# Both halves of the edge attributes made by Pool alone, with the next load issued ahead of the stores

**Profiler page.** The page is one execution under the profiler, slowest core; times in us unless marked ns, Lnnn a source line. Parts: engine busy times, 40 slices in busy tenths (PEclk is TensorE's granted clock), DMA queues, the critical chain, the costliest instruction groups (busy, mean ns, idle before and its releaser), DMA issues. The chain is left out here.

```text
span 2233.6 us, 46635 instructions
## 1 busy us (share of the span) xinstructions
PE 1932.1 (87%) x18497; PEld 1634.0 (73%) x18497; DVE 1195.1 (54%) x3480; ACT 622.9 (28%) x1791; POOL 792.6 (35%) x742
## 2 busy tenths in 40 slices
PE   4578679898986598999982799999999999999868
PEld 4578655555554465555551799999999999999858
DVE  8934566666664466666665544444444444445435
ACT  6834411111111111111110333333333333334234
POOL 2534177777775577777775000000000000000000
PEclk9899889999998699999996899999999999999979
DMA  3024355555554465555553000000000000000000
GB/s 78 1 81 134 101 146 150 146 153 151 153 154 116 101 157 152 146 159 147 153 148 95 3 2 2 2 2 2 2 2 2 2 2 2 2 2 2 1 3 23
DMA packets 147834, 160.59 MB, mean 72 GB/s; under 512 B 43485, under 2 KB 132792, under 8 KB 147617
## 3 DMA queue, kind: packets, MB, share of 16 engines
q1 hardware_dynamic: 93561, 79.04, 13.3%
q0 software_dynamic: 22128, 34.74, 7.8%
q10 hardware_dynamic: 31928, 43.84, 5.5%
HBM read 101.76 MB, written 55.75 MB: 71 GB/s over the span
## 5 line engine op out<-in xcount | busy, mean ns | idle before, releaser
L1225 POOL DMA_INDIRECT c_gathered<-messages,idx_all x624 | 649.1, 1040 | 190.8 <-issue 182.8
L804 PE MATMUL l_ps<-rows,counts 125*128 125x192 f16 x5625 | 470.9, 247 | 61.1 <-DVE rows L876 55.6
L804 PEld LDWEIGHTS l_ps<-rows,counts 125*128 125x128 f16 x5625 | 467.7, 98 | 63.1 <-issue 55.9
L1256 PE MATMUL c_taken<-c_hot,rows 125*96 125x512 f16 x1300 | 497.8, 383 | 0.0
L1257 PE MATMUL c_taken<-c_hot,rows 125*96 125x512 f16 x1300 | 496.5, 382 | 0.0
L804 PE MATMUL l_ps<-l_u,counts 125*128 125x192 f16 x5625 | 470.3, 247 | 7.3 <-DVE l_u L900 4.3
L804 PEld LDWEIGHTS l_ps<-l_u,counts 125*128 125x128 f16 x5625 | 467.7, 98 | 8.6 <-DVE l_u L900 4.7
L1294 DVE TENSOR_SCALAR c_hot<-c_offset_srcs 125x512 f16<-125x512 f16 x1300 | 307.5, 297 | 59.7 <-PE c_taken L1257 54.8
L893 DVE SCALAR_TENSOR_TENSOR l_uf<-l_ps,l_cf,l_wide 125x96 f32<-125x96 f32 x400 | 126.7, 317 | 334.2 <-ACT l_wide L841 334.2
L1351 ACT ACTIVATE c_back<-c_tr 128x384 f32<-128x384 f32 x208 | 102.2, 491 | 690.6 <-PE c_tr L1265 683.5
L1304 DVE TENSOR_TENSOR_SCAN c_scanned<-c_mask,c_scanned,c_msg 96x512 f32<-96x512 bf16 x156 | 198.2, 1271 | 89.5 <-PE c_msg L1245 87.8
(11 more groups left out here) (252 smaller groups left out, 1583.1 us busy)
## 6 DMA issues: line engine op xcount, KB each, us to landing
running_max<-c_back ACTq DMA_DIRECT2D x208, 192.0 KB, 2.6
c_attr<-attr_halves SPq DMA_DIRECT2D x412, 64.0 KB
c_mask<-segment_mask SPq DMA_DIRECT2D x206, 96.0 KB, 2.9
c_gathered<-messages,idx_all POOLq DMA_INDIRECT x624
l0a_raw<-in_ea_t SPq DMA_DIRECT2D x34, 195.3 KB
c_srcs<-sources SPq DMA_DIRECT2D x50, 128.0 KB, 3.3
attr_halves<-l0a_hi SPq DMA_DIRECT2D x34, 97.7 KB
attr_halves<-l0a_lo SPq DMA_DIRECT2D x34, 97.7 KB
```

The lines of the kernel that those rows point to most:

```text
L804: return pe.matmul(ps[:, t % HB, 0:2 * F], at[:, k, t * P:t * P + 128], u[hop % 2][:, k, :], start=(k == 0), stop=(k == T - 1), skip_group ...
L1225: pool.indirect_dma_start(out=gat[:, i % 2, j, :], out_offset=None, in_=c["y_d"], in_offset=bass.IndirectOffsetOnAxis(ap=idx_all[:, i * IT ...
L1256: pe.matmul(bank_of(i, GG), y[:, t, 0:F], one_hot, start=(t == 0), stop=False)
```

**Timings so far.**

| what | value |
| --- | --- |
| median of 3 runs | 2234.62 us |
| profiled execution, its own time | 2235.38 us |
| its span in the trace | 2233.6 us |
| attribute work: first load issued, first cast, last subtraction | 120.32, 134.78, 235.65 us |
| casts on ScalarE (80x625, fp32 to fp16) | 34, 24.2 us busy, 40.2 us idle before them on the load |
| subtractions on Pool | 34, 46.8 us busy, 73.7 us idle before them on the cast |
| issuing on SyncE: load, store of hi, store of lo | mostly 0.43, 0.30, 0.43 us |
| TensorE busy in 135 to 235 us | 87.7 of 100 us |
| granted TensorE clock in 135:160, 160:185, 185:210, 210:235 | 1.00, 1.00, 0.80, 1.00 |

**Computes.**

```python
def hop(h):                                   # layer 0, twice; layer 2, 16 times
    return segment_sum(norm[:, None] * h[src], dst, num_segments=N)

def _egnn_conv(x, src, dst, edge_attr, W_msg, W_edge, W_root, b):   # layer 1, twice
    msg = x[src] @ W_msg + edge_attr @ W_edge
    agg = segment_max(msg, dst, num_segments=x.shape[0])
    agg = where(isneginf(agg), 0.0, agg)
    return agg + x @ W_root + b

x = _layernorm(x + hop(hop(x)))                                       # layer 0
c1 = leaky_relu(_egnn_conv(x, ..., edge_attr_32, W1_...))             # layer 1
c2 = leaky_relu(_egnn_conv(c1, ..., edge_attr_32, W2_...))
x = _layernorm(x + c2)
# layer 2: 16 hops with teleport; layer 3: two graph convolutions
```

**Change tried.** The cast to `hi` moves from ScalarE to Pool. Pool casts piece n+1 and then subtracts piece n. SyncE issues the load of piece n+2 ahead of the two stores of piece n. The buffers stay two of each kind.

```diff
@@ class AttrHalves
         for n in range(NPREP):
             sp.wait_ge(self.s_lo, n + 1)
+            if n + 2 < NPREP:
+                load(n + 2)
             for to, half in zip(self.to_d, (self.hi, self.lo)):
                 sp.dma_start(to[:, n * PREP:(n + 1) * PREP], half[:, n % 2, :]).then_inc(self.s_stored[n % 2], 16)
-            if n + 2 < NPREP:
-                load(n + 2)
...
-    def scalar(self, act, n):
-        act.wait_ge(self.s_raw[n % 2], 16 * (n // 2) + 16)
-        if n >= 2:
-            act.wait_ge(self.s_stored[n % 2], 32 * (n // 2))
-        act.copy(self.hi[:, n % 2, :], self.raw[:, n % 2, :]).then_inc(self.s_hi, 1)
-
     def gpsimd(self, pool):
-        for n in range(NPREP):
-            pool.wait_ge(self.s_hi, n + 1)
+        def cast(n):
+            pool.wait_ge(self.s_raw[n % 2], 16 * (n // 2) + 16)
             if n >= 2:
                 pool.wait_ge(self.s_stored[n % 2], 32 * (n // 2))
+            pool.tensor_copy(self.hi[:, n % 2, :], self.raw[:, n % 2, :]).then_inc(self.s_hi, 1)
+
+        cast(0)
+        for n in range(NPREP):
+            if n + 1 < NPREP:
+                cast(n + 1)
+            pool.wait_ge(self.s_hi, n + 1)
             pool.tensor_tensor(self.lo[:, n % 2, :], self.raw[:, n % 2, :], self.hi[:, n % 2, :], ALU.subtract).then_inc(self.s_lo, 1)
@@ hops, ScalarE's program
-                    while halves and halves.done < NPREP and halves.done * (count * T - 10) <= (hop * T + t) * NPREP:
-                        halves.scalar(act, halves.done)
-                        halves.done += 1
```

More of the change, by code:

```diff
@@ L636, in __init__ @@
         self.s_hi, self.s_lo = c["sem"](f"{tag}_hi"), c["sem"](f"{tag}_lo")
-        self.done = 0
         self.from_d = c["ea_t"].rearrange("r e -> (r e)").rearrange("(p c) -> p c", p=HP)
```

**Estimate beforehand.** Pool, in order with its round trips unhidden, was to bound the first hops' block: 33 pieces of 5.7 us, 188 us, plus about 8 us at the end, moving the next stage from 254 to 322: +68, 2302 us, range 2270 to 2336.

**After the run.** The edit cost 2.8% of the run time.

The kernel takes 2296.51 us, the median of 8 runs (2295.13 to 2299.0), against 2234.11 us before (8 runs, 2231.98 to 2238.95): a ratio of 1.0279, 95% interval 1.0268 to 1.0291, or 62.4 us more. The profiled execution took 2297.0 us, its span 2295.2 us.

The account below looks back on a forecast made before the run.

Parts of the forecast that it names:

- That nothing of the round trip is hidden: On Pool, each cast waits out the load and stores started by the subtraction just before; 5.7 us per piece.
- Which transfer ends it, and when: After a subtraction's end, the load lands at about 2.7 us and the second store at 3.4 us, before the cast.
- The cast on Pool: Each piece's cast on Pool was put at 0.9 us, between a memset's 0.9 ns per element and the subtraction's 2.2.
- The count of rounds: Pool's attribute work was taken as 33 pieces of 5.7 us, 188 us; first subtraction ending near 126.5, last near 315.
- What follows the last subtraction: At the block's end, landing stores and ten state stores on SyncE add about 8 us; next stage starts near 322.
- When the halves were ready before: In the kernel before, the making of the halves ends at 237.8 us, well before the block's end.
- The hops' gain bringing nothing: First hops, relieved of ScalarE's waits, finish earlier but wait at the block's end, so they gain nothing.
- The other side: Waits stay hidden: Pool 2.3 us a piece, ending near 205; TensorE's 12.3 us idle returns: 2222 us. Chance of faster 0.04.

**Why the prediction was right.**

The main cause of the measured outcome is the place of the cast. With it ahead of the previous piece's subtraction, and with two buffers, every piece waits for the round trip that the subtraction just before it has started. Pool stood 114.0 us in front of casts, 3.56 us for each of 32; with the cast put directly in front of its own subtraction, and all else of the change kept, the kernel took 2217.6 us instead of 2296.5, less than the 2236.9 us of the kernel before on the same chip. The order of load and stores is not the cause: with the stores issued ahead of the load again and the cast still ahead, the kernel took 2301.4 us.

- **That nothing of the round trip is hidden.** Right. The prediction read it from what the cast of piece n+1 needs, its raw piece and its free buffer: both are set going by the subtraction of piece n-1, which ends just before that cast. The trace has this wait in front of 32 casts, 3.4 us at the least.
- **Which transfer ends it, and when.** Forecast: the load at 2.7 us from the end of the subtraction, the second store at 3.4. Measured: with a third buffer of hi, so that the cast waits for the load alone, 2.84 us on the mean (the kernel took 2271.4 us); with two, 3.56 us on the mean. That made the estimate 32 x 0.16 = 5 us too short. The store was put in at 2.6 us from its issue, the landing time of another store. The Trainium skill, in "DMA: Bandwidth & Descriptors", section "Anatomy of one DMA — SWDGE (gpsimd) path", puts a fixed part of about 2.0 us on every DMA of the path that it fitted, which is not the one used here, most of it the receipt of the written data. The trace agrees in kind: a cast starts 2.68 us after the issue of the 97.7 KB store it waited for (139.31 to 141.99), hardly less than the 2.70 us after which a load of twice the bytes is in use (138.66 to 141.36, with the third buffer of hi).
- **The cast on Pool.** Too high: put at 0.9 us, it takes a median of 0.704, about what ScalarE needed (0.713). That made the estimate 32 x 0.2 = 6 us too long. The guess was a point between a memset's rate and the two-input subtraction's; 625 elements in 704 ns are 1.1 ns each, half of the subtraction's 2.2. The Trainium skill's "GPSIMD Engine Reference", section "Engine selection", says that one-input operations there run at roughly line rate and two-input ones about half as fast as on VectorE; no run here has these two operations on VectorE, and what the trace shows is the one-input cast at twice the rate of the two-input subtraction on Pool itself.
- **The count of rounds.** The sum took 33 full rounds; the last subtraction has no cast and no wait in front of it, so there are 32 and a bare subtraction, 4 us less. From the first subtraction's start to the last one's it is 125.66 to 306.7 us, 181 us, where the sum had 188. The first ended at 127.4 us, where 126.5 was forecast.
- **What follows the last subtraction.** Forecast 8 us, measured 7.1 (308.1 to 315.19): waiting for the stores, then the ten state stores, then the block's end.
- **When the halves were ready before.** Put at 237.8 us, which is where the issue of the last store ended (237.39 + 0.43). They had landed by 239.6 us, when SyncE went on to the state stores. No term of the sum rests on it.
- **The hops' gain bringing nothing.** Right. Relieved of casts on ScalarE, the hops end 18 us earlier, and TensorE then idles for 86.7 us at the block's end. The gain is real: it shows at once when the attribute work ends in time, as in the kernel with the cast beside its subtraction, where the next stage starts at 234.16 instead of 253.99 us. Before, TensorE had stood idle for 12.8 us in the block (7.3 and 5.5 us in front of its two groups of matmuls), and the 625 matmuls of the second hop took 56.5 us; after, 51.7 us and no idle time. 12.8 + 4.8 = 17.6 us of the 18. The 4.8 us were no term of the prediction. They go with TensorE's granted clock, which before was 0.80 of full speed between 185 and 210 us and afterwards 1.00. From 195 to 200 us it was 0.60, so for most of that stretch at the lower of its two levels (1.2 and 2.4 GHz), and TensorE, busy all of it, did 40 matmuls, where it did 63 in the next 5 us at 1.00. From 180 to 185 us, before the clock fell, TensorE had been busy for 2.94 us only.

So the mechanism held, and the total of +68 us against a measured +62.4 was too high by the cast (6 us) and by the wait and cast of the round that doesn't exist (4 us), partly offset by the longer wait (5 us). That the errors lay on both sides made the total closer than its terms were.

The other side was priced at 2222 us, for the case that the waits stay hidden. With the cast beside its own subtraction they are mostly hidden, and the kernel took 2217.6 us: the price was about right, though Pool was through at 224.8 us and not at 205, and the gain was TensorE's idle time together with those 4.8 us. The order of two instructions decides which side comes.

**What to carry to other kernels.**

Before moving work ahead of its turn on an in-order engine, list for each wait which earlier instruction of the same engine starts the transfer that it waits for, and how much work lies between. With two buffers, running one piece ahead in the program takes away the one piece of work that hid the round trip; here, issuing the stores ahead of the load gave nothing back (2301.4 us), a third buffer of one kind gave back 25 us (2271.4), and the cast put directly in front of its own subtraction gave back all of it and more (2217.6). More buffers of every kind that is waited for were not tried.

Look also at who leaves a block last. Work that had been done 17 us before the block's end (last subtraction done at 237.0, next stage started at 253.99) set that end once a piece took 5.6 us instead of about 3.0, although it began 10 us earlier (first subtraction at 125.7 instead of 135.6); and the gain on the main path was then worth nothing.

**What was not expected.**

VectorE is slowed where Pool works beside it. The five scalings of a finished group of tiles, in the kernel before, with Pool done:

```profile
251.40 1.28 DVE L746 TENSOR_SCALAR x_state<-x_state,l_n_less,l_n_y 125x96 f32<-125x96 f32 x5
```

and the same five in the kernel after, with a cast and a subtraction on Pool in the same time:

```profile
232.97 2.76 DVE L746 TENSOR_SCALAR x_state<-x_state,l_n_less,l_n_y 125x96 f32<-125x96 f32 x5
233.11 0.74 POOL L660 CAST l0a_hi<-l0a_raw 80x625 f16<-80x625 f32 x1 [3.53 <-DMA attr_halves<-l0a_lo]
233.82 1.36 POOL L667 TENSOR_TENSOR l0a_lo<-l0a_raw,l0a_hi 80x625 f16<-80x625 f32 x1
```

That is 1.48 us more for five operations of about 0.26 us. The Trainium skill's "SBUF — State Buffer", section "SBUF: two separate sides", has a port pair that the two engines share, locked for a whole instruction, where VectorE runs in a two-port mode or has two inputs in SBUF. The rows fit this, but no run isolated it. It is not new with the change; what is new is that it strikes these scalings: in the kernel before, the update of a state tile took a median of 0.94 us in the 14 of 25 cases that fell beside one of Pool's subtractions, and 0.32 us in the others. One of either kind:

```profile
229.91 1.37 POOL L667 TENSOR_TENSOR l0a_lo<-l0a_raw,l0a_hi 80x625 f16<-80x625 f32 x1 [2.97 <-ACT l0a_hi L660]
230.45 0.94 DVE L908 SCALAR_TENSOR_TENSOR x_state<-l_uf,dsqrt,x_state 125x96 f32<-125x96 f32 x1
...
241.46 0.32 DVE L908 SCALAR_TENSOR_TENSOR x_state<-l_uf,dsqrt,x_state 125x96 f32<-125x96 f32 x1
```

All 14 end 0.11 to 0.12 us after Pool's subtraction does, whether they began early or late in it (here 231.39 against 231.28). So VectorE's instruction is not merely slower: it ends only once Pool's is through.

That cost the hops nothing that shows: TensorE had no idle time in them after the change.
